# Block sweep: four transposed operands go through TensorE whole as fp32 and are split into two fp32r parts on leaving PSUM

## The diff under test

Before, ScalarE rounded q, q1, the normalised block and the mean feature to a high fp32r part, VectorE subtracted to get the low part, and TensorE transposed both parts by fp32r products with the identity: four matmuls for each tile. After, TensorE transposes the fp32 tile itself with two transposes into the first half of the bank, ScalarE copies the bank to the high part, and VectorE subtracts that part from the bank to give the low part. The bank is free, and the transposed operand ready, when VectorE is done. The three split buffers and their semaphores are gone.

```diff
@@ buffers
-        qs = sb("qs", [TOK, 2, D], F32R)
-        q1s = sb("q1s", [TOK, 2, D], F32R)
-        xn2s = sb("xn2s", [TOK, 2, D], F32R)
...
@@ -1025,14 +1020,12 @@
         eps_added = sem("eps2_added")
         rstd_ready = sem("rstd2_ready")
         xn_ready = sem("xn2_ready")
-        xnh_ready = sem("xn2h_ready")
-        xnl_ready = sem("xn2l_ready")
         xt_filled = sem("xt2_filled")
+        xth_ready = sem("xt2h_ready")
         xt_ready = sem("xt2_ready")
         feat_added = sem("feat_added")
-        feath_ready = sem("feath_ready")
-        featl_ready = sem("featl_ready")
         featt_filled = sem("featt_filled")
+        featth_ready = sem("featth_ready")
         featt_ready = sem("featt_ready")
         logits_filled = sem("logits_filled")
         soft_v = sem("soft_v")
@@ -1096,6 +1089,14 @@
             return p_2[0] if alone(s) else p_z
+        def turned(bank):
+
+            return bank[:, 0:KT * TP].rearrange("p (k t) -> p k t", k=KT)[:, :, 0:TOK]
+
+        def low_turned(parts, bank):
+
+            return nc.vector.tensor_tensor(parts[:, LO], turned(bank), parts[:, HI], ALU.subtract)
+
         def macros(engine, step):
             for J in (0, 1):
@@ -1210,7 +1211,7 @@
                             po.wait_ge(feat_added, s.J * ADDS + (b - 1))
                         elif s.has_m(-1):
-                            po.wait_ge(featl_ready, s.J)
+                            po.wait_ge(featt_filled, s.J)
                         po.tensor_tensor(feat[:, :], xn2[:, 0, :] if b == 1 else feat[:, :], xn2[:, b % 2, :],
                                          ALU.add).then_inc(feat_added, 1)
                     for n in weight_jobs(s, 1):
@@ -1246,15 +1247,12 @@
                         act.wait_ge(xt_filled, s.m(b))
                         if b % GRP == 0 and s.has_m(b - 8):
                             act.wait_ge(copied[b // GRP], s.J * 16)
-                        nc.scalar.copy(xt_new[:, :, :, b, :].rearrange("p h k t -> p (h k) t"),
-                                       bank_x(s)[:, 0:4 * TP].rearrange("p (c t) -> p c t", t=TP)[:, :, 0:TOK]
-                                       ).then_inc(xt_ready, 1)
+                        nc.scalar.copy(xt_new[:, HI, :, b, :], turned(bank_x(s))).then_inc(xth_ready, 1)
                     if retrieves(s) and s.i == 14:
                         act.wait_ge(featt_filled, s.J + 1)
                         act.wait_ge(zb_filled, s.m(B - 1))
-                        nc.scalar.copy(q1_t[:, :, :, :].rearrange("p h k t -> p (h k t)"),
-                                       bank_x(s)[:, 0:4 * TP]).then_inc(featt_ready, 1)
+                        nc.scalar.copy(q1_t[:, HI, :, 0:TOK], turned(bank_x(s))).then_inc(featth_ready, 1)
                 def step(s):
                     b = s.tile(2)
@@ -1269,14 +1267,7 @@
                         act.wait_ge(qt_filled, s.m(b))
                         if s.has_m(b - 1):
                             act.wait_ge(za_filled, s.m(b - 1))
-                        nc.scalar.copy(q_t[:, :, :, :].rearrange("p h k t -> p (h k t)"),
-                                       bank_q(s)[:, 0:4 * TP]).then_inc(qt_ready, 1)
-                    b = s.tile(0)
-                    if b is not None:
-                        act.wait_ge(q_loaded[b % 4], s.J * 32 + 16 * (b // 4 + 1))
-                        if s.has_m(b - 1):
-                            act.wait_ge(qt_filled, s.m(b - 1))
-                        nc.scalar.copy(qs[:, HI, :], qin[:, b % 4, :]).then_inc(qh_ready, 1)
+                        nc.scalar.copy(q_t[:, HI, :, 0:TOK], turned(bank_q(s))).then_inc(qth_ready, 1)
                     if not alone(s):
                         normed_copies(s)
                     if retrieves(s) and s.i == 15:
@@ -1300,22 +1291,7 @@
                             act.wait_ge(zb_filled, s.m(b - 1))
                         elif s.has_m(-1):
                             act.wait_ge(logits_filled, s.J)
-                        nc.scalar.copy(q1_t[:, :, :, :].rearrange("p h k t -> p (h k t)"),
-                                       p_t[:, 0:4 * TP]).then_inc(q1t_ready, 1)
-                    b = s.tile(2)
-                    if b is not None:
-                        act.wait_ge(q1_ready, s.m(b))
-                        if s.has_m(b - 1):
-                            act.wait_ge(q1t_filled, s.m(b - 1))
-                        nc.scalar.copy(q1s[:, HI, :], q1[:, b % 3, :]).then_inc(q1h_ready, 1)
-                    b = s.tile(5)
-                    if b is not None:
-                        act.wait_ge(xn_ready, s.m(b))
-                        if b > 0:
-                            act.wait_ge(xt_filled, s.m(b - 1))
-                        elif s.has_m(-1):
-                            act.wait_ge(featt_filled, s.J)
-                        nc.scalar.copy(xn2s[:, HI, :], xn2[:, b % 2, :]).then_inc(xnh_ready, 1)
+                        nc.scalar.copy(q1_t[:, HI, :, 0:TOK], turned(p_t)).then_inc(q1th_ready, 1)
                     for n in weight_jobs(s, 1):
                         i, e = jobs[n]
                         act.wait_ge(w_loaded[n % RING], 16 * (n // RING + 1))
@@ -1326,10 +1302,6 @@
                             wait_low(act, n)
                     if s.has(0):
                         relu(s, 0, p_1, 0, h1f, h1s, l1_filled, (l2_filled, s.n(1, 2)), h1l_ready, h1h_ready)
-                    if retrieves(s) and s.i == 13:
-                        act.wait_ge(feat_added, (s.J + 1) * ADDS)
-                        act.wait_ge(xt_filled, s.m(B - 1))
-                        nc.scalar.copy(xn2s[:, HI, :], feat[:, :]).then_inc(feath_ready, 1)
                     if alone(s):
                         normed_copies(s)
@@ -1366,6 +1338,15 @@
                 def soft(k, s, ins):
                     ins.then_inc(soft_v, 1)
                     dve.wait_ge(soft_v, s.J * SOFT + k)
+
+                def normed_lows(s):
+                    b = s.tile(6)
+                    if b is not None:
+                        dve.wait_ge(xth_ready, s.m(b))
+                        low_turned(xt_new[:, :, :, b, :], bank_x(s)).then_inc(xt_ready, 1)
+                    if retrieves(s) and s.i == 14:
+                        dve.wait_ge(featth_ready, s.J + 1)
+                        low_turned(q1_t[:, :, :, 0:TOK], bank_x(s)).then_inc(featt_ready, 1)
                 def step(s):
                     if s.has(2) and s.i == 2:
@@ -1398,6 +1379,10 @@
                         dve.wait_ge(sa_ready, s.m(b))
                         nc.vector.tensor_tensor(q1[:, b % 3, :], qin[:, b % 4, :], rs[:, :],
                                                 ALU.add).then_inc(q1_ready, 1)
+                    b = s.tile(1)
+                    if b is not None:
+                        dve.wait_ge(qth_ready, s.m(b))
+                        low_turned(q_t[:, :, :, 0:TOK], bank_q(s)).then_inc(qt_ready, 1)
                     if retrieves(s) and s.i == 15:
                         dve.wait_ge(logits_filled, s.J + 1)
@@ -1416,17 +1401,14 @@
                                                            ALU.mult))
                     if s.has(2):
                         mix(s, 1)
-                    b = s.tile(0)
-                    if b is not None:
-                        dve.wait_ge(qh_ready, s.m(b))
-                        nc.vector.tensor_tensor(qs[:, LO, :], qin[:, b % 4, :], qs[:, HI, :],
-                                                ALU.subtract).then_inc(ql_ready, 1)
+                    if not alone(s):
+                        normed_lows(s)
                     b = s.tile(5)
                     if b is not None:
                         dve.wait_ge(rstd_ready, s.m(b))
                         if s.has_m(b - 2):
                             dve.wait_ge(feat_added, s.J * ADDS + max(b - 2, 1 if b > 1 else 0))
-                            dve.wait_ge(xnl_ready, s.m(b - 2))
+                            dve.wait_ge(xt_filled, s.m(b - 2))
                         nc.vector.tensor_scalar(xn2[:, b % 2, :], res[:, b, :], mv[:, b % 2, 0:1], rstd[:, b % 2, :],
                                                 ALU.subtract, ALU.mult).then_inc(xn_ready, 1)
                     if s.has(1):
@@ -1447,34 +1429,26 @@
                                                 ALU.add).then_inc(res_ready, 1)
                         dve.wait_ge(res_ready, s.m(b))
                         nc.vector.bn_stats(stats[:, :], res[:, b, :]).then_inc(stat_ready, 1)
-                    b = s.tile(2)
+                    b = s.tile(3)
                     if b is not None:
-                        dve.wait_ge(q1h_ready, s.m(b))
-                        nc.vector.tensor_tensor(q1s[:, LO, :], q1[:, b % 3, :], q1s[:, HI, :],
-                                                ALU.subtract).then_inc(q1l_ready, 1)
+                        dve.wait_ge(q1th_ready, s.m(b))
+                        low_turned(q1_t[:, :, :, 0:TOK], p_t).then_inc(q1t_ready, 1)
```

(41 more changed lines are left out.)

## What the kernel has to compute

```python
h = tok(x, blur_kernel)
h = h + attn(layernorm(h), ...)
h = h + ffn(layernorm(h), ...)

def lmm(Ws, bs, x):                       # in attn; new weights after one AdamW step
    for i in range(2):
        x = x + silu(x @ Ws[i] + bs[i])
    return x
retrieved = lmm(nWs, nbs, x @ Wq)

def ffn(x, ...):
    feat = mean(x, axis=0)
    w = softmax(feat @ Wr + br)
    h = relu(bn(einsum('bfd,edh->bfeh', x, W1) + b1))
    h = relu(bn(einsum('bfeh,ehk->bfek', h, W2) + b2))
    y = einsum('bfeh,ehd->bfed', h, Wo) + bo
    return einsum('bfed,fe->bfd', y, w)
```

## The kernel as it stood

| | |
|---|---|
| median of 3 runs | 2953.7 us (2951.29 to 2954.44) |
| profiled execution | 2954.85 us, span 2953.0 us |
| TensorE (PE) busy | 2702.0 us, 92% |
| VectorE (DVE) busy | 2049.0 us, 69% |
| ScalarE (ACT) busy | 1747.5 us, 59% |
| GpSimd (POOL) busy | 700.1 us, 24% |
| granted TensorE clock, mean | 0.971 of full speed |

### Profiler output for the unedited kernel

The page is one execution under the profiler, slowest core; times in us unless marked ns, Lnnn a source line. Parts: engine busy times, 40 slices in busy tenths (PEclk is TensorE's granted clock), DMA queues, the critical chain, the costliest instruction groups (busy, mean ns, idle before and its releaser), DMA issues.

```text
span 2953.0 us, 51153 instructions
## 1 busy us (share of the span) xinstructions
PE 2702.0 (92%) x16320; PEld 2353.0 (80%) x16320; DVE 2049.0 (69%) x4603; ACT 1747.5 (59%) x3454; POOL 700.1 (24%) x1082
## 2 busy tenths in 40 slices
PE   4878787787889589999999999999999999999998
PEld 3667666666677579898989898898989898989987
DVE  5978797797987756575767666666657575666654
ACT  2433343343343557776767777777777676767665
POOL 6554454454552321011010010111101101010000
PEclk8999999999999689999999999999999999999999
DMA  3111111111110410111100010101011110001000
GB/s 107 59 69 47 48 59 58 54 61 40 68 35 23 121 49 25 39 32 37 36 24 25 26 46 26 47 25 47 25 40 32 37 36 29 25 22 45 22 22 15
DMA packets 79640, 124.34 MB, mean 42 GB/s; under 512 B 3963, under 2 KB 72362, under 8 KB 77354
## 3 DMA queue, kind: packets, MB, share of 16 engines
q1 hardware_dynamic: 79354, 120.87, 12.7%
HBM read 59.42 MB, written 36.86 MB: 33 GB/s over the span
## 4 chain that ended last, share of the span: by engine, by line
PE 64%; issue 1%; POOL 1%; DVE 0%; ACT 0%; DMA 0%; SPq 0%; ACTq 0%; DVEq 0%; POOLq 0%
PE p L1491 55%; PE p_z L1491 5%; PE p_t L1499 4%; PE p_z L1549 1%; POOL ffn_w L1220 0%; PE p_z L1563 0%; PE p L1499 0%; POOL rstd L1203 0%; DMA qin<-q_dram 0%; POOL feat L1214 0%; POOL var_eps L1198 0%; DVE xn L1430 0%; PE p_z L1559 0%; ACT q_t L1272 0%; ACT xt_new L1249 0%
## 5 line engine op out<-in xcount | busy, mean ns | idle before, releaser
L1491 PE MATMUL p<-ffn_w,h2s 128*125 128x256 f32 x4608 | 601.8, 282 | 7.0 <-issue 4.5
L1491 PEld LDWEIGHTS p<-ffn_w,h2s 128*125 128x125 f32 x4608 | 575.6, 186 | 28.4 <-issue 12.1
L1491 PE MATMUL p<-h1s,ffn_w 128*128 128x500 f32 x2304 | 560.9, 392 | 1.0 <-DVE h1s L1363 1.0
L1491 PE MATMUL p<-xt_use,ffn_w 128*128 128x500 f32 x2304 | 558.4, 391 | 0.0
L1363 DVE TENSOR_TENSOR h2s<-h2f,h2s 128x500 fp32r<-128x500 f32 x384 | 261.9, 682 | 426.6 <-ACT h2s L1240 426.5
L1491 PEld LDWEIGHTS p<-xt_use,ffn_w 128*128 128x128 f32 x2304 | 427.5, 189 | 79.9
L1491 PEld LDWEIGHTS p<-h1s,ffn_w 128*128 128x128 f32 x2304 | 420.5, 189 | 76.8 <-DVE h1s L1363 1.2
L1235 ACT ACTIVATE h2f<-p,bn_shift,bn_scale 128x500 f32<-128x500 f32 x384 | 295.3, 769 | 249.8 <-PE p L1491 249.8
L1363 DVE TENSOR_TENSOR h1s<-h1f,h1s 128x500 fp32r<-128x500 f32 x384 | 260.5, 678 | 176.2 <-ACT h1s L1240 174.9
L1356 DVE SCALAR_TENSOR_TENSOR acc<-p,gate,acc 125x256 f32<-125x256 f32 x768 | 327.7, 475 | 53.0 <-PE p L1491 42.4
L1235 ACT ACTIVATE h1f<-p,bn_shift,bn_scale 128x500 f32<-128x500 f32 x384 | 297.8, 776 | 11.1 <-PE p L1491 11.1
(11 more groups left out here) (213 smaller groups left out, 4434.3 us busy)
## 6 DMA issues: line engine op xcount, KB each, us to landing
xt_use<-xt_new SPq DMA_DIRECT2D x24, 1000.0 KB, 10.3
h_dram<-hbuf SPq DMA_DIRECT2D x24, 500.0 KB
q_dram<-qbuf SPq DMA_DIRECT2D x96, 125.0 KB
qin<-q_dram SPq DMA_DIRECT2D x96, 125.0 KB
res<-h_dram SPq DMA_DIRECT2D x96, 125.0 KB
out_dram<-acc SPq DMA_DIRECT2D x24, 500.0 KB
rows<-in_x_dram SPq DMA_DIRECT2D x8, 1250.0 KB
rows<-in_x_dram SPq DMA_DIRECT2D x8, 1000.0 KB
```

The lines of the kernel that those rows point to most:

```text
L1491: last = mm(dst, left(h, k), right(g, k), start=start and n == 1, stop=stop and n == 3 * KT, skip_group_check=True)
```

## Timing with the edit

Run time went down by 1.6%.

The kernel after takes 2905.5 us (median of 4 runs, 2903.6 to 2906.9) against 2954.1 us (2951.3 to 2956.5) for the kernel before on the same chip: 48.6 us less, ratio 0.9835 with the 95% interval [0.9818, 0.9852].

A forecast was written before the change was run, and what follows sets the result against it. The prediction took TensorE to bound the block sweep and summed -60 us (transposes) + 33 us (wait for VectorE) = -27 us, about 2926 us, range 2895 to 2952; faster 0.80, same 0.10, slower 0.10.

The forecast's parts named there:

- 0.20 us a set: TensorE in the block sweep: two fp32 transposes for four fp32r matmuls save 0.20 us per call, 60 us in all.
- the two prices: TensorE time per call: 0.39 us for four fp32r matmuls, 0.14 us to the next product for an fp32 pair.
- What was given back: Steps 6, 7, 8 of each sixteen: normalised transposes wait 1.0 us for VectorE's subtraction on q, 33 us in all.
- the length of q1's sum: VectorE's addition ahead of the subtraction on q: taken as 0.76 us, ending at about 2409.1.
- ScalarE's relief: ScalarE loses three casts a tile and copies half the columns; it does not bound the sweep, so this buys nothing.
- The way to the other side: Strongest case against the forecast: -36 + 33 + 29, giving 2980 us; slower had chance 0.10.
- an fp32 pair holds TensorE 0.27 us: Case against, transposes: pairs hold TensorE twice the row read, so the saving is only 36 us.
- VectorE, waiting in order for ScalarE: Case against: VectorE delays layers 2 and 3 by 0.3 us in each of 96 retrieval steps, 29 us.

## Afterwards

### Why the prediction was right, and which terms were mis-sized

**What made it faster.** TensorE bounds the block sweep, and each transposing instruction holds it for about 0.105 us in fp32 and 0.11 us in fp32r. Two fp32 transposes in place of four fp32r matmuls save 0.21 us or a little more, 300 times: 63 us. This is the main cause of the 48.6 us, and three measurements bear on it. With the four fp32r matmuls of each operand (a set) sent twice in the kernel before, the kernel took 125.7 us more, and its steps grew by 0.45 us a set. With the two fp32 transposes sent twice in the kernel after, the kernel took 61.8 us more, and its steps grew by 0.21 us a pair; the difference is 0.24. And from the kernel before to the kernel after the steps without a new wait lost 0.20 to 0.28 us a set (8.70 to 8.50 us with one, 9.99 to 9.55 with two; one step with 0.51 us for one set is told of below).

The prediction took 0.20 us a set, 60 us in all; that term held. Its reading of the two prices did not. It read 0.39 us for a set and 0.14 for a pair from where the next product starts, and both are 0.06 to 0.07 too small, since that product also lasts longer. The errors cancel in the difference, which is luck, and for taking 0.20 where its own two prices give 0.25 it gave no reason.

The Trainium skill (TensorE: Matmul & The Clock Gate, "LDWEIGHTS (loading the stationary operand)") gives the nanoseconds of a weight load as its columns divided by 1.2; for 128 columns that is an estimate of 107 ns. The trace agrees: 0.105 to 0.11 us per transposing instruction, each of which loads 128 columns of the tile. By that rule the number of loads counts, and the change halved it; no run here tells the load from the product of the same instruction.

**What was given back.** The prediction said that the PSUM bank shared by q, q1 and the normalised rows comes free only after VectorE's subtraction, that this stands behind the sum that makes q1, and that TensorE would wait for it in steps 6, 7 and 8 of each sixteen, 1.0 us each time, 33 us in all. The place was right. The size is 24.5 us: with VectorE's subtraction on q moved ahead of q1's product and sum the kernel took 2881.0 us and those three steps were 0.55, 0.86 and 0.84 us shorter. The term was mis-sized most in step 6. The forecast read the length of q1's sum, 0.76 us, from a later step. In step 6 GpSimd has no feature sum to do for the first tile, and q1's sum takes 0.42 us; in steps 7 and 8 GpSimd's sum (0.74 us) runs at the same time and it takes 0.76. There the subtraction was done 2.40 us behind the start of q's transposes (2355.23 against 2352.83), where the forecast had 2.56. Here is step 6 of the kernel after; the next subtraction and the transposes come that much earlier:

```profile
2342.98 0.42 DVE L1380 TENSOR_TENSOR q<-qin,rs 125x256 f32<-125x256 f32 x1
2343.33 0.41 DVE L1098 TENSOR_TENSOR q_t<-p_t,q_t 128x250 fp32r<-128x250 f32 x1
2343.66 0.86 DVE L1328 SCALAR_TENSOR_TENSOR acc<-p,gate,acc 125x256 f32<-125x256 f32 x2
2343.79 0.43 PE L1471 MATMUL p_t<-eye,xn 125*128 125x125 f32 x2 [0.34 <-DVE q_t L1098]
```

The idle that the profile prints (0.34 us here, 0.67 in steps 7 and 8) is smaller than what the wait cost, since the ends of matmuls are modelled and the last one still counts as busy. The lengths of steps give the cost.

**What the prediction did not have.** In the kernel before TensorE stood idle once a block in the middle of layer 3, just behind the transpose of the gate, with "issue" as the only cause named:

```profile
2323.65 0.27 PE L1559 MATMUL p_z<-eye,gate_new 125*8 125x125 f32 x1
2323.68 0.95 PE L1491 MATMUL p<-ffn_w,h2s 128*125 128x256 f32 x6
2325.10 0.88 PE L1491 MATMUL p<-ffn_w,h2s 128*125 128x256 f32 x6 [0.47 <-issue]
```

In the kernel after the same twelve matmuls run through without a break:

```profile
2438.69 0.27 PE L1531 MATMUL p_z<-eye,gate_new 125*8 125x125 f32 x1
2438.71 1.67 PE L1465 MATMUL p<-ffn_w,h2s 128*125 128x256 f32 x12
```

That step holds no changed transpose and went from 9.14 to 8.36 us. The kernel runs blocks 2 to 11 in a loop (`Fori(2, NJ)` in `macros`), which jumps back nine times, and nine of the ten breaks stand behind those nine jumps (the tenth, 0.15 us, stands just ahead of one). Behind the same transpose ahead of the loop (1208.35 us) and after it (2801.83 us) the twelve run through in the kernel before too.

```profile
2801.83 0.27 PE L1559 MATMUL p_z<-eye,gate_new 125*8 125x125 f32 x1
2801.86 1.65 PE L1491 MATMUL p<-ffn_w,h2s 128*125 128x256 f32 x12
```

The nine steps lost 0.74 us each in the mean, about 7 us in all. Why the break went is open. It was absent with the casts put back, with the subtraction moved, and with the fp32r sets doubled (more instructions than before), and it came back, at the same nine jumps, with the fp32 pairs doubled (the same step took 8.92 to 10.97 us), so it doesn't follow the number of TensorE's instructions alone; no run was made for it.

**ScalarE's relief.** The prediction gave it no value. It has a small one: before, ScalarE's cast of q waited once a block for the load of q (2.4 us at most, 9 times between 1250 and 2900 us), and what stood behind the cast was late. The step 2 to 3 lost 0.51 us where its one set explains 0.21, which leaves 0.3 us, about 3 us over 11 blocks. With ScalarE's three casts a tile put back the kernel was 6.8 us slower, some 4 of them in this one step of each block; so 7 us bound the casts from above. The copies that became half as wide were not put back, but the steps leave little for them: outside step 2 to 3 and the three steps with the wait, a step lost what its sets explain.

**The sum.** -63 (transposes) + 24.5 (the wait) - 7 (the break) - 3 (the cast behind the load) = -48.5 us against -48.6 measured. That it fits to 0.1 is chance: each term is good to a few us, and the two profiled executions differ by 51.1. The prediction had -60 + 33 = -27. Of the 21.5 us between the sums, 8.5 were the wait taken too long, 7 the break and 3 the cast that it did not know of, and 3 the transposes.

**The way to the other side.** The prediction's strongest case against itself had two parts that together bring 2980 us. The first was that an fp32 pair holds TensorE 0.27 us, so that only 36 us are saved; it holds it 0.21. The second was that VectorE, waiting in order for ScalarE, would delay layers 2 and 3 by 0.3 us a step. It did not come: apart from the three steps with the wait, every step that holds a set is 0.20 us a set or more shorter than before, and none is longer than with the subtraction moved ahead.

### What to carry to other kernels

Where TensorE is the bound, count its instructions: a transpose of 128 columns cost no more in fp32 (0.105 us) than in fp32r (0.11), so transpose the whole value once and split it on the way out of PSUM. The split then lengthens the time that the bank is held, so put the instruction that frees the bank ahead of work that nobody waits for on its engine; here that one move was worth half as much again as the change. Price a new wait from the step in which it falls, as the same instruction can take 0.42 us in one step and 0.76 in the next.

### What the runs showed of the hardware

- Start to start, a transposing instruction with 125 or 126 moving columns takes 0.105 us in fp32 and 0.11 us in fp32r, though its record lasts 0.27 us in both. The start of the next product behind a pair (0.13 us) is not the pair's price either: the product behind it lasted 0.08 us longer.
- VectorE's sum of two SBUF tiles of 125x256 took 0.42 us alone and 0.76 us beside a GpSimd sum of 0.74 us. Its product with one operand in PSUM took 0.42 us even when it lay wholly beside the GpSimd sum, as it did in step 7 with the subtraction moved ahead:

```profile
2346.78 0.74 POOL L1215 TENSOR_TENSOR feat<-feat,xn 125x256 f32<-125x256 f32 x1
2346.93 0.42 DVE L1383 TENSOR_TENSOR rs<-p_z,rsg 125x256 f32<-125x256 f32 x1
```

  The Trainium skill (SBUF — State Buffer, "Who interferes with whom") says that a VectorE instruction with two SBUF inputs contends with a GpSimd instruction that reads SBUF, and one with a single SBUF input does not. The traces agree.
- TensorE can lose 0.7 us to an idle that the profile calls "issue" each time a loop over blocks jumps back (nine of nine jumps in the kernel before), and this comes and goes with edits elsewhere in the program: four of the six kernels here do not have it.
